# Gate and up projections of a mixture-of-experts block: the weights held still and the tokens moved

### Which function is being tuned?

```python
def _L0_ffn_ref(hidden_states, gate_w, w_gate_proj, w_up_proj, w_down_proj):
    x = hidden_states.reshape(-1, H)
    router_logits = x @ gate_w.T
    masked_w, _count = _masked_routing(router_logits)   # top 8, softmax, 0 elsewhere
    g = jnp.einsum('th,eih->tei', x, w_gate_proj)
    u = jnp.einsum('th,eih->tei', x, w_up_proj)
    h = jax.nn.silu(g) * u
    h = h * masked_w[:, :, None]
    out = jnp.einsum('tei,ehi->th', h, w_down_proj)
    return out.reshape(B, S, H)
x = x + jnp.tanh(g_xattn[0]) * _L0_xattn_ref(ctx_1024, _layernorm(x, axis=-1), ...)
x = x + jnp.tanh(g_ffn[0]) * _L0_ffn_ref(_layernorm(x, axis=-1), ...)
```

### Which lines change?

In the gate and up products the 128 x 128 blocks of weights become the stationary operand and x the moving one, so that units lie on partitions and tokens in columns, in the layout the down projection needs. The units are reordered on the host: each block of 128 holds four units of each of the 32 experts, so that one tile, the routing weights repeated four times and transposed, fits all blocks. VectorE multiplies the gates by this tile, then by up. All chunks go down in 16-bit parts; VectorE takes the low parts of four of them (`ON_VECTOR`) and GpSimd the other four, ScalarE makes all eight high parts. Gate and up have three banks each. One filler of TensorE in the scan (`keep_pace`) is doubled.

```diff
-EC = 4
-CU = EC * UNITS
-CHUNKS = E // EC
-CM = CU // P
-M = CHUNKS * CM
+Q = P // E
+M = UNITS // Q
+CM = 3
+CU = CM * P
+CHUNKS = M // CM
+SUMS = 3
+ON_VECTOR = (0, 1, 2, 4)
...
         def G(c):
-            return ps[:, c % 2, 0:CU]
+            return ps[:, c % SUMS, 0:CU]
...
-        def TP(c):
-            return ps[:, (4, 6)[c % 2], 0:CU]
+        weT = ps[:, 6, 0:T]
...
(GpSimd)
-            for c in range(3, 6):
+            for c in range(3, 7):
                 split_low(c, 0)
                 split_low(c, 1)
-            split_low_down(2)
-            split_low(6, 0)
-            split_low(6, 1)
             split_low_down(3)
-            split_low_down(4)
             split_low(7, 0)
             split_low(7, 1)
...
(ScalarE)
-            def keep_hidden(c):
-                act.wait_ge(hT_psum, c + 1)
+            def hidden_high(c):
+                act.wait_ge(h_done, c + 1)
                 if c >= 2:
                     act.wait_ge(down_done, c - 1)
-                out = hT_whole(c) if c < WHOLE else hT[:, c % 2, 0, :]
-                nc.scalar.activation(out, TP(c), ACT.Copy).then_inc(hT_kept, 1)
+                nc.scalar.activation(hT[:, c % 2, 0, :], hh[:, c % 2, :], ACT.Copy).then_inc(hT_kept, 1)
...
(VectorE)
             def weighted(c):
+                dve.wait_ge(silu_done, c + 1)
+                gates = sg[:, c % 2, :].rearrange("p (i t) -> p i t", i=CM)
+                nc.vector.tensor_tensor(gates, gates, weT.unsqueeze(1).to_broadcast([P, CM, T]),
+                                        ALU.mult).then_inc(routed, 1)
                 dve.wait_ge(up_ready, c + 1)
-                dve.wait_ge(silu_done, c + 1)
+                dve.wait_ge(routed, c + 1)
                 if c >= 2:
-                    dve.wait_ge(hT_psum, c - 1)
-                for e in range(EC):
-                    units = slice(e * UNITS, (e + 1) * UNITS)
-                    n = c * EC + e
-                    ins = nc.vector.scalar_tensor_tensor(hh[:, c % 2, units], U(c)[:, units], we[:, n:n + 1],
-                                                         sg[:, c % 2, units], ALU.mult, ALU.mult)
-                ins.then_inc(h_done, 1)
+                    dve.wait_ge(hT_kept, c - 1)
+                nc.vector.tensor_tensor(hh[:, c % 2, :], U(c), sg[:, c % 2, :], ALU.mult).then_inc(h_done, 1)
+            split_low_down(0)
+            dve.wait_ge(weT_psum, 1)
             weighted(0)
             for c in range(CHUNKS):
                 if c + 1 < CHUNKS:
                     weighted(c + 1)
-                if c >= WHOLE:
-                    dve.wait_ge(hT_kept, c + 1)
-                    nc.vector.tensor_tensor(hT[:, c % 2, 1, :], TP(c), hT[:, c % 2, 0, :],
-                                            ALU.subtract).then_inc(hT_low, 1)
+                dve.wait_ge(h_done, c + 1)
+                dve.wait_ge(hT_kept, c + 1)
+                nc.vector.tensor_tensor(hT[:, c % 2, 1, :], hh[:, c % 2, :], hT[:, c % 2, 0, :],
+                                        ALU.subtract).then_inc(hT_low, 1)
+                n = {0: 1, 1: 2, 3: 4}.get(c)
+                if n is not None:
+                    split_low_down(n)
...
(TensorE)
             def product_of(c, w, bank, ready):
                 part = slot(c)
+                blocks = [slice(i * P, (i + 1) * P) for i in range(CM)]
                 for k in range(H):
                     pe.wait_ge((xhi0_ready, xhi1_ready)[k], 1)
-                    mm(bank, xhi[:, k, :], part[:, 0, w, k, :], start=(k == 0), stop=False)
-                    mm(bank, xhi[:, k, :], part[:, 1, w, k, :], start=False, stop=False)
+                    for a in range(2):
+                        for i, units in enumerate(blocks):
+                            mm(bank[:, units], part[:, a, w, k, units], xhi[:, k, :],
+                               start=(k == 0 and a == 0 and i == 0), stop=False, skip_group_check=True)
                 if c == 0 and w == 0:
                     logits()
                 for k in reversed(range(H)):
                     pe.wait_ge(xlo_ready, 2 - k)
-                    ins = mm(bank, xlo[:, k, :], part[:, 0, w, k, :], start=False, stop=(k == 0))
+                    for units in blocks:
+                        ins = mm(bank[:, units], part[:, 0, w, k, units], xlo[:, k, :], start=False, stop=(k == 0),
+                                 skip_group_check=True)
                 ins.then_inc(ready, 1)
-            def hidden(c):
-                pe.wait_ge(h_done, c + 1)
...
-                for i in range(CM):
-                    ins = nc.tensor.transpose(TP(c)[:, i * P:(i + 1) * P], hh[:, c % 2, i * P:(i + 1) * P], ident[:, :])
-                ins.then_inc(hT_psum, 1)
+            def routing():
+                pe.wait_ge(we_ready, 1)
+                nc.tensor.transpose(weT, we[:, :, :].rearrange("p e q -> p (e q)"), ident[:, :]).then_inc(weT_psum, 1)
...
             for c in range(2):
                 gate(c)
                 up(c)
+            routing()
             for c in range(CHUNKS - 2):
                 gate(c + 2)
...
-                hidden(c)
                 up(c + 2)
-                if c == CHUNKS - 3:
-                    hidden(CHUNKS - 2)
                 down(c)
-            hidden(CHUNKS - 1)
             down(CHUNKS - 2)
             down(CHUNKS - 1)
```

More of the change, by code:

```diff
@@ L36 @@
 PARTS = SPLIT * 2 * NS
-EC = 4
-CU = EC * UNITS
-CHUNKS = E // EC
-CM = CU // P
-M = CHUNKS * CM
+Q = P // E
[5 more added lines that the diff above has]
+ON_VECTOR = (0, 1, 2, 4)
 FILL_START, FILL_CONV, FILL_DT, FILL_STEP, FILL_NORM = 8, 2, 1, 4, 2
-WHOLE = 2
 def columns(parts):
@@ L153, in build @@
         rden = sb("rden", [P, 1])
-        we = sb("we", [P, E])
+        we = sb("we", [P, E, Q])
         sg = softplus[:, 0:2 * CU].rearrange("p (c u) -> p c u", c=2)
@@ L157, in build @@
         hT = sb("hT", [P, 2, 2, CU], F16)
-        def hT_whole(c):
-            return hT[:, c % 2, :, :].rearrange("p a c -> p (a c)").bitcast(F32)
         ob = softplus[:, 4 * CU:4 * CU + DI]
@@ L222, in G @@
         def G(c):
-            return ps[:, c % 2, 0:CU]
+            return ps[:, c % SUMS, 0:CU]
         def U(c):
-            return ps[:, 2 + c % 2, 0:CU]
-        def TP(c):
-            return ps[:, (4, 6)[c % 2], 0:CU]
+            return ps[:, SUMS + c % SUMS, 0:CU]
+        weT = ps[:, 6, 0:T]
         first_in, small_in, ident_in, later_in = sem("first_in"), sem("small_in"), sem("ident_in"), sem("later_in")
@@ L277, in build @@
         xhi0_ready, xhi1_ready, xlo_ready = sem("xhi0_ready"), sem("xhi1_ready"), sem("xlo_ready")
[L279 to L284, removed]
+        high_done, low_gate, low_up, high_down, vector_low, pool_low, hT_low = (
+            sem("high_done"), sem("low_gate"), sem("low_up"), sem("high_down"), sem("vector_low"), sem("pool_low"),
+            sem("hT_low"))
+        weT_psum, g_ready, up_ready, silu_done, routed, h_done, hT_kept, down_done = (
+            sem("weT_psum"), sem("g_ready"), sem("up_ready"), sem("silu_done"), sem("routed"), sem("h_done"),
+            sem("hT_kept"), sem("down_done"))
         out_ready = sem("out_ready")
@@ L385, in split_low_down @@
             def split_low_down(c):
-                pool.wait_ge(high_down, c - WHOLE + 1)
+                pool.wait_ge(high_down, c + 1)
                 nc.gpsimd.tensor_tensor(wd_parts(c)[:, 1, :, :], wd[:, c * CM:(c + 1) * CM, :], wd_parts(c)[:, 0, :, :],
-                                        ALU.subtract).then_inc(low_down, 1)
+                                        ALU.subtract).then_inc(pool_low, 1)
             pool.wait_ge(later_in, 16)
@@ L586, in _ @@
             nc.scalar.activation(rs2[:, :], lv2[:, :], ACT.Exp, scale=-0.5).then_inc(x_rstd, 1)
+            split_high_down(0)
             act.wait_ge(xnT_psum, 1)
@@ L599, in silu @@
                 nc.scalar.activation(sg[:, c % 2, :], G(c), ACT.Silu).then_inc(silu_done, 1)
-            def keep_hidden(c):
-                act.wait_ge(hT_psum, c + 1)
+            def hidden_high(c):
+                act.wait_ge(h_done, c + 1)
                 if c >= 2:
                     act.wait_ge(down_done, c - 1)
-                out = hT_whole(c) if c < WHOLE else hT[:, c % 2, 0, :]
-                nc.scalar.activation(out, TP(c), ACT.Copy).then_inc(hT_kept, 1)
+                nc.scalar.activation(hT[:, c % 2, 0, :], hh[:, c % 2, :], ACT.Copy).then_inc(hT_kept, 1)
             silu(0)
-            split_high_down(WHOLE)
             silu(1)
[L611 to L618, removed]
-                if c == CHUNKS - 3:
-                    act.wait_ge(xn_ready, 1)
-                    nc.scalar.activation(x2[:, :], xp, ACT.Copy).then_inc(x2_kept, 1)
+            act.wait_ge(xn_ready, 1)
+            nc.scalar.activation(x2[:, :], xp, ACT.Copy).then_inc(x2_kept, 1)
+            split_high_down(1)
+            hidden_high(0)
+            silu(2)
+            split_high(6)
+            hidden_high(1)
+            silu(3)
```

(81 more changed lines are left out.)

### What does the profiler show before the change?

How to read it: one execution, slowest core, us unless ns; L and a number is a source line. 1 busy time by engine, 2 the same in 40 slices (tenths; PEclk the granted TensorE clock), 3 DMA queues, 4 the chain that set the end, 5 groups by cost and what they waited for, 6 DMA issues and landing times.

```text
span 72.9 us, 1345 instructions; the slowest of 8 cores (72.0 to 72.9 us)
## 1 busy us (share of the span) xinstructions
PE 66.6 (91%) x436; PEld 49.1 (67%) x436; DVE 45.8 (63%) x106; ACT 51.5 (71%) x109; POOL 57.7 (79%) x63
## 2 busy tenths in 40 slices
PE   5999889889999989999999889999999999999930
PEld 2378469348799969969973256677777777778820
DVE  4019945897999989998996548465052543618620
ACT  3386399879639999999999388958445981819300
POOL 2059904499999699987999999999999789998600
PEclk9999999999999999999999999999999999999999
DMA  1979999999999999989500000000000000000002
GB/s 9 210 182 233 283 347 290 357 270 330 338 351 381 317 357 317 324 298 340 209 0 0 0 0 0 0 0 0 0 9 0 0 0 0 0 0 0 0 0 72
DMA packets 2582, 10.62 MB, mean 146 GB/s; under 512 B 520, under 2 KB 1032, under 8 KB 2320
## 3 DMA queue, kind: packets, MB, share of 16 engines
q1 hardware_dynamic: 2432, 10.52, 46.3%
q10 hardware_dynamic: 144, 0.02, 0.2%
HBM read 10.41 MB, written 0.13 MB: 145 GB/s over the span
## 4 chain that ended last, share of the span: by engine, by line
PE 57%; ACT 13%; DVE 11%; issue 8%; POOL 6%; DVEq 0%; POOLq 0%; ACTq 0%
PE ps L1074 8%; PE ps L1039 7%; PE ps L1040 7%; PE ps L1045 7%; POOL ET L371 5%; PE ps L826 5%; PE ps L937 4%; PE ps L1056 4%; PE ps L1065 4%; PE ps L947 3%; PE ps L833 2%; DVE ch L636 2%; DVE ch L640 2%; ACT early L525 2%; ACT L446 2%
## 5 line engine op out<-in xcount | busy, mean ns | idle before, releaser
L380 POOL TENSOR_TENSOR early<-wgu,early 128x768 f16<-128x768 f32 x8 | 12.9, 1640 | 0.0
L331 POOL TENSOR_TENSOR diagA<-ident,Aneg 128x256 f32<-128x256 f32 x14 | 8.2, 613 | 3.4 <-DVE Aneg L628 3.4
L801 DVE SCALAR_TENSOR_TENSOR softplus<-ps,we,softplus 128x96 f32<-128x96 f32 x32 | 7.9, 309 | 4.5 <-PE ps L1045 3.4
L826 PE MATMUL ps<-zeros 128*128 128x512 bf16 x26 | 8.9, 459 | 1.0 <-POOL zeros L312 0.9
L606 ACT ACTIVATE hT<-ps 128x384 f16<-128x384 f32 (+1 forms) x8 | 3.9, 492 | 8.2 <-PE ps L1056 8.2
L514 ACT ACTIVATE dA<-dt,Aneg 128x127 f32<-128x127 f32 x28 | 8.9, 392 | 0.0
L371 POOL TENSOR_TENSOR ET<-ET,duT 128x512 f32<-128x512 f32 x6 | 7.7, 1280 | 1.3 <-ACT ET L508 1.2
L713 DVE TENSOR_TENSOR_SCAN X<-dA,ps 128x512 f32<-128x512 f32 x7 | 8.5, 1215 | 0.3 <-ACT dA L514 0.2
L811 DVE TENSOR_TENSOR hT<-ps,hT 128x384 f16<-128x384 f32 x6 | 3.4, 558 | 8.1 <-ACT hT L606 8.1
L937 PEld LDWEIGHTS ps<-Bh,ET 128*128 128x128 f32 x56 | 6.9, 191 | 1.3 <-issue 1.0
L937 PE MATMUL ps<-Bh,ET 128*128 128x1 f32 x56 | 7.1, 247 | 0.7 <-POOL ET L371 0.4
(11 more groups left out here) (159 smaller groups left out, 163.8 us busy)
## 6 DMA issues: line engine op xcount, KB each, us to landing
wgu<-w_gu SPq DMA_DIRECT2D x8, 768.0 KB, 17.2
wd<-w_dn SPq DMA_DIRECT2D x2, 1536.0 KB, 19.7
pk<-first SPq DMA_DIRECT2D x1, 257.5 KB, 2.9
xzs<-xz SPq DMA_DIRECT2D x1, 256.0 KB, 4.6
pk<-later SPq DMA_DIRECT2D x1, 193.0 KB, 4.7
xrs<-xr SPq DMA_DIRECT2D x1, 128.0 KB, 14.7
out<-softplus SPq DMA_DIRECT2D x1, 128.0 KB, 2.0
ident<-eye SPq DMA_DIRECT2D x1, 64.0 KB, 2.9
```

The lines of the kernel that those rows point to most:

```text
L331: nc.gpsimd.tensor_tensor(diagA[:, h, i:i + PAIR, :], ident[:, :].unsqueeze(1).to_broadcast([P, PAIR, P]), Aneg[:, h * NS + PAIR * s:h * N ...
L380: nc.gpsimd.tensor_tensor(lo.rearrange("p k c -> p (k c)"), wgu[:, c, w, :, :].rearrange("p k c -> p (k c)"), hi.rearrange("p k c -> p (k ...
L801: ins = nc.vector.scalar_tensor_tensor(hh[:, c % 2, units], U(c)[:, units], we[:, n:n + 1], sg[:, c % 2, units], ALU.mult, ALU.mult)
L826: ins = mm(ps[:, bank, :], zeros[:, :].to_broadcast([P, P]), zeros[:, :].to_broadcast([P, 512]), start=True, stop=True, skip_group_check=True)
```

### How long did it take before?

| | value |
|---|---|
| time, median of 3 runs | 74.68 us (74.49 to 74.68) |
| the profiled execution's own time | 74.71 us |
| its span, slowest core | 72.9 us (all cores 72.0 to 72.9) |
| PE busy | 66.6 us, 91% |
| PEld busy | 49.1 us, 67% |
| DVE busy | 45.8 us, 63% |
| ACT busy | 51.5 us, 71% |
| POOL busy | 57.7 us, 79% |
| granted PE clock, every one of 40 slices | 0.9 or more |
| DVE L811, low part of hidden units, x6 | 3.4 us busy, 8.1 us idle before it |
| ACT L606, high part of hidden units, x8 | 3.9 us busy, 8.2 us idle before it |
| POOL L380, low parts of gate and up, 128x768, each | 1.64 us |
| POOL L387, low parts of down, 128x768, each | 1.65 us |

### Faster or slower?

Run time went up by 1.7%.

| | before | after |
|---|---|---|
| time, median | 74.69 us (10 runs) | 75.93 us (9 runs) |
| ratio to before | | 1.0174, 95% interval 1.0159 to 1.0189 |
| span of the profiled execution, slowest core | 72.9 us | 74.2 us |
| PE busy | 66.6 us, 91% | 65.2 us, 88% |
| DVE busy | 45.8 us, 63% | 58.5 us, 79% |

The change made the kernel 1.24 us slower; 2.3 us faster was forecast.

A forecast was written before the change was run, and what follows sets the result against it. TensorE was taken to bound the last third, from first gate product to final store; -2.6 - 0.6 + 0.1 + 0.9 = -2.2 us, at best -3.1, led to a forecast of 72.4 us, range 71.4 to 74.2 us.

The forecast's parts named there:

- TensorE sets the end of this stage: From the first gate product to the final store, TensorE is the limit, with the granted clock at 1.0 throughout.
- Removed: 2.6 us of transposes, 0.6 us of fp32 matmuls: On TensorE, 24 hidden-unit transposes go (2.6 us); fp32 down matmuls of the first two chunks become 16-bit (0.6 us).
- 128-column matmuls with a weight load each: 57 ns, 0.9 us in all: Each of 16 gate and up products costs 1.03 us instead of 0.98, as 18 narrow matmuls; 0.9 us added.
- VectorE takes on four splits, but sat idle 8 us around its subtractions: VectorE's added splits in the last third were expected to fit in its 8 us of idle time.
- GpSimd loses two splits, 3.3 us, and so keeps ahead: GpSimd, done 1.3 us before TensorE, has two splits of 1.65 us fewer, more than TensorE gains.
- 0.1 to 0.4 us of stall around the routing tile: Expected stall at the routing tile, first on VectorE's way to the first down product: 0.1 to 0.4 us.
- The way to be slower: Weight loads hide badly, 70 ns per matmul: +4.5 against -3.1 us, ending near 76.1 us; slower by over 0.3%: 0.11.

### Why was the prediction wrong?

**Main cause.** The change gives VectorE subtractions whose two inputs both lie in SBUF, while GpSimd makes the same kind of subtraction all through this stage. The two hold each other up: on VectorE 768 columns took 2.40 us and 384 columns 0.89 us; with GpSimd's subtractions from the gate products on left out and TensorE reading the high parts in their place, the same number of matmuls, it was 0.96 and 0.55 us, and the kernel took 72.32 us, 0.9615 of the kernel before on the same chip, where the changed kernel had 1.0174 of it. A round of VectorE's work for one chunk, split included, took 4.24 us beside GpSimd and 2.53 without, and TensorE needs 3.0 us for a chunk. VectorE thereby fell behind through the first three chunks, and TensorE, which runs last, waited three times 1.2 us for the low part of the hidden units. These 3.6 us, and 0.3 us of smaller waits, are more than the 2.6 us that TensorE's changed work had saved.

The rule is stated in the Trainium skill, SBUF — State Buffer, section "Who interferes with whom": "A DVE instruction with two SBUF inputs contends with a GpSimd instruction that reads SBUF", and an instruction with at most one SBUF input, outside its two-port modes, does not. The traces agree on both halves: 0.96 to 2.40 us for the first kind, 558 ns with and without GpSimd for the second. The same section of the Trainium skill also says that the shared ports are an exclusive lock. A subtraction that ended 0.8 us after the GpSimd instruction beside it, about its whole length alone (0.95), agrees.

Point by point:

- **TensorE sets the end of this stage.** Right for the kernel before and for the work that is left: with GpSimd quiet only 0.3 us of waiting was left. Wrong for the changed kernel, where VectorE set the pace through the first three chunks.
- **Removed: 2.6 us of transposes, 0.6 us of fp32 matmuls.** Right; both are gone from the trace. The second term has a slip, as 1.29 less 1.02 us is 0.27 a chunk and not 0.29; the 16-bit matmuls measured 0.98 us, so 0.6 in all holds.
- **128-column matmuls with a weight load each: 57 ns, 0.9 us in all.** Right in kind, a little dear: 56 ns, 0.5 us in all. The feared 70 ns did not come, and the loads hide. The 76.1 us that they would have given are close to the measured 75.93 by chance.
- **"VectorE takes on four splits, but sat idle 8 us around its subtractions".** This step failed, in the size of its terms and in what it left out: the sum had no wait for VectorE beyond 0.1 to 0.4 us, and TensorE waited 3.6 us. Four splits were never priced; they took 9.1 us in all (1.92 and three times 2.40), and a round of 4.24 us does not fit a chunk that TensorE can pass in 3.0 us. And the subtraction of the hidden units, 0.56 us before with an input in PSUM, had moved to SBUF with the transposes gone and took 0.89. That all VectorE's work fits when it is not held up was shown: without GpSimd's it does. With GpSimd's work in place and VectorE's four splits left out, the kernel took 72.97 us, with 0.5 us of the first wait left.
- **GpSimd loses two splits, 3.3 us, and so keeps ahead.** It kept ahead of TensorE, which never waited for it, but the 3.3 us were not gained: its last split ended at 69.2 us, 0.5 us later than before, as the splits that took 1.64 us now took up to 2.37.
- **0.1 to 0.4 us of stall around the routing tile.** It cannot be told apart from the 1.2 us wait at the first down product of the changed kernel; with GpSimd quiet 0.3 us was left there.
- **The way to be slower** was sought in the weight loads; the one that came, VectorE behind, was looked at and dismissed by an average of idle time.

What the forecast left out is what GpSimd and VectorE do to each other. With GpSimd's part taken away, TensorE's stretch from the first gate product to the closing instruction was 25.08 us, 2.4 less than the kernel before; the sum had 2.2 less, ahead of any stall. The sum of TensorE was sound; the rate at which its inputs come was not asked.

The order of VectorE's work was not at fault: with the hidden units' subtraction ahead of the next chunk's multiplications, two of the three waits stayed and the kernel took 78.29 us. Nor was it mended by taking two of the four splits away and sending the first two chunks down in fp32: 76.66 us. There the next split was held up to 4.1 us on six of eight cores, and on five of them the clock fell after it; on the two others TensorE's stretch was 26.6 us, 2.1 shorter than in the changed kernel.

### What carries over to other kernels?

Before giving an idle VectorE an operation, look where its inputs lie and what GpSimd does at that time: here the price with both inputs in SBUF beside a reading GpSimd was 1.6 times (384 columns) and 2.5 times (768 columns) the price alone in the median, in one run more than four times, and GpSimd slowed down too (1.64 us became up to 2.37). When a change takes a pass through PSUM away, ask which later operations read from there, as they now read from SBUF. And compare an engine's added work with the period of one chunk on the engine that sets the pace, not with the idle time of the stage.

### What did the runs show of the hardware?

- Back-to-back 16-bit matmuls of 128 columns, each with a 128 x 128 weight load of its own, started every 56 ns (18 in 1.01 us), though the profile gives 98 ns to one load: the loads hidden behind matmuls cost 3% over 384 columns a load (0.163 us each, a product 0.98 us).
- A 768-column VectorE subtraction beside GpSimd took 1.28, 1.92, 2.40, 2.49 or 4.09 us, and 0.95 to 0.96 without it. The 4.09 us reach over the end of one GpSimd instruction and through a second one: the wait is not bounded by the instruction that is running.
- After a stretch in which TensorE was busy for 1.13 us of 3.40, its granted clock was 0.53 in the next 3.6 us on one core; on another core of the same execution, busy for the same 1.13 us of 3.40, it stayed 1.00. The first core took 1.6 us longer for the stage.
